# Attention stage: the layer normalisation's last step on ScalarE instead of VectorE

## Chip, cores and metric

One core of one Trainium2 chip runs the whole kernel. The metric is the device time in microseconds (us). The engines are TensorE (PE; PEld is its weight load), VectorE (DVE), ScalarE (ACT), GpSimd (POOL) and SyncE (SP), which issues most DMAs.

## What is computed

The reference, cut to what matters (in shorthand):

```
def _layernorm(x, axis=-1, eps=1e-05): return (x - mean) / sqrt(var + eps)

# attention: x (2, 2048, 512), ctx_1024 (2, 77, 512), 16 heads of 32
Q = (_layernorm(x) @ W_Q + b_Q)   K = ctx @ W_K + b_K   V = ctx @ W_V + b_V
attn = softmax(Q K^T / sqrt(32))  # over the 77 context rows, per head
x = x + (attn V) @ W_O + b_O

# feed-forward: a tree of 255 sigmoid gates, 256 leaves
gate = sigmoid(_layernorm(x) @ Wq.T @ routers.T)
leaf_prob = product of g or 1 - g along the 8 levels of the tree
x = x + (leaf_prob @ leaf_values) @ Wout_w.T + Wout_b
```

## The kernel before

The 4096 rows of x are cut into NT = 32 tiles of 128 rows. x stays in SBUF for the whole kernel (`xs`, read by `tile_of_x(i)`). First weights are loaded, scaled and split into fp16 high and low halves; then an attention loop handles one tile i per iteration, and a feed-forward loop handles pairs of tiles. Instructions are written by hand per engine, one program each, and semaphores join them; `iterations_a` and `iterations_b` give the iterations, some unrolled and some in register loops. Each engine carries out its own list in the order in which it is written.

Attention is a software pipeline. In iteration i four groups g = 0 to 3 (four heads each) of tile i are handled, and other tiles' steps are placed between them:

- PE, per group: `scores` (L464), `probs_T` of the group before (L477), `pv` (L489), and then either half of the query projection of tile i+2 (`q_chunks`, L500 and L504, in g = 0 and 1) or half of the output projection of tile i-2 (`project`, L528, in g = 2 and 3).
- DVE, per group: `row_max` (L828), `less_max` (L836), `probs_low` (L842); in g = 0 and 1 also `inverse_sums` (L851) and `context` (L857) of tile i-1; `residual` (L868) in g = 0; `q_low` (L863) in g = 3.
- ACT, per group: `probs_high` (L1097), `exp` (L1091); `ctx_high` (L1103) in g = 0 and 2, `q_high` (L1076) in g = 3.
- POOL: `ctx_low` (L1257) twice, `x_low` (L1248), `x_bias` (L1252), `rstd_of` (L1242 and L1244).

The layer normalisation of a tile runs ahead of it: `stats(i+5)` (L809) in g = 2 and `aggregate(i+5)` (L815) in g = 3 on DVE put mean and variance into `mv`; `rstd_of(i+5)` on POOL makes `rstd` = (variance + eps) to the power -0.5; in the next iteration, where this tile is i+4, `normalise` (L820) on DVE in g = 1 writes `xn`; `x_high` (L1081) on ACT in g = 2 and `x_low` on POOL split it into fp16 halves `xnh`; SP transposes them by DMA into `xT` (`turn_x`, L320). Queries then go by DMA to DRAM (`q_rows`) and back into `qs` (`stack_queries`, L333 and L338). Iterations -4 to -1 fill the pipeline; `first_scales` holds tile 0's statistics. The feed-forward stage has its own normalisation already in the form that the change brings to attention: `b_rstd_of` on POOL and `b_x_normalise` (L1165) on ACT.

Of the kernel before, what the change touches and what calls it, by code (L numbers as in the profile page):

```python
# [22 lines left out]
ALU = mybir.AluOpType  # L23
ACT = mybir.ActivationFunctionType
# [27 lines left out]
def build(nc, x, ctxT, W_Q, b_Q, b_Qr, W_K, b_K, W_V, b_V, W_O, b_O, Wq, routersT, leafvT, WoutT, Wout_b,  # L52
          eye, eye16, ones_cols, out):
    ctx = ExitStack()
    with ctx:
# [3 lines left out]
        def sem(name):  # L59
            return ctx.enter_context(nc.semaphore(name))  # L60
# [89 lines left out]
        def tile_of_x(i):  # L150
            return xs[:, bass.ds(i * D, D)]
# [24 lines left out]
        qs_in = [sem("qs_in0"), sem("qs_in1")]  # L176
        vd_zero, vd_ones = sem("vd_zero"), sem("vd_ones")
        vd_in = [sem(f"vd_in{b}") for b in range(B)]
        stats_done, aggr_done, veps_done, rstd_done, xn_done, xnh_done, xnl_done, xb_done = (sem(n) for n in (
            "stats_done", "aggr_done", "veps_done", "rstd_done", "xn_done", "xnh_done", "xnl_done", "xb_done"))  # L180
        q_mm, qh_done, ql_done = (sem(n) for n in ("q_mm", "qh_done", "ql_done"))
        s_mm, max_done, sub_done, exp_done, pT_mm, pTh_done, pTl_done, pv_mm = (sem(n) for n in (
            "s_mm", "max_done", "sub_done", "exp_done", "pT_mm", "pTh_done", "pTl_done", "pv_mm"))
# [9 lines left out]
        def wait(eng, s, v):  # L193

            if not isinstance(v, int) or v > 0:
                eng.wait_ge(s, v)
# [493 lines left out]
        def _(dve):  # L690
# [113 lines left out]
            def stats(i):  # L804

                if isinstance(i, int) and i < NT // 2:
                    dve.wait_ge(x_first_in if i < 2 else x_in[i // XQ], 16)
                wait(dve, rstd_done, i)
                nc.vector.bn_stats(st6[:, 0, :], tile_of_x(i)).then_inc(stats_done, 1)  # L809

            def aggregate(i):
# [1 line left out]
                if isinstance(i, int):  # L813
                    wait(dve, stats_done, i + 1)
                nc.vector.bn_aggr(mv[:, 0, :], st6[:, 0, :]).then_inc(aggr_done, 1)  # L815

            def normalise(i):
                wait(dve, rstd_done, i + 1)
                wait(dve, xnl_done, i)
                nc.vector.tensor_scalar(xn[:, 0, :], tile_of_x(i), mv[:, 0, 0:1], rstd[:, 0:1], ALU.subtract,  # L820
                                        ALU.mult).then_inc(xn_done, 1)

            def s_of(g):
                return s_bank(g % 2).rearrange("p (h s) -> p h s", h=HG)
# [46 lines left out]
            def body(i, par, b, b_before):  # L871
                if isinstance(i, int) and i == -4:
                    first_scales()
                    keys_scale()
                    query_weights_low([0, 1])
                    normalise(0)
                    keys_low()
                    query_weights_low([2, 3])
                    query_bias_low()
                    stats(1)  # L880
                    aggregate(1)
                    return
                if isinstance(i, int) and i == NT:
                    residual(i - 3)
                for g in range(NG):
# [34 lines left out]
                        context(i - 1, 1)  # L920
                    if g == 0 and has(i, -3) and not (isinstance(i, int) and i >= NT):
                        residual(i - 3)
                    if g == 1 and has(i, 4):
                        normalise(i + 4)
                    if g == 2 and has(i, 5):
                        stats(i + 5)
                    if isinstance(i, int) and (i, g) == (3, 3):
# [118 lines left out]
        def _(act):  # L1046
# [26 lines left out]
            def q_high(i, par):  # L1073
                wait(act, q_mm, i + 1)
                wait(act, qs_in[1 - par], stacked(i - 1, 1 - par))
                nc.scalar.activation(qh[:, 0], q_bank, ACT.Copy).then_inc(qh_done, 1)  # L1076

            def x_high(i, par):
                wait(act, xn_done, i + 1)
                wait(act, xT_in[par], turned(i - 2, par))  # L1080
                nc.scalar.activation(xnh[:, par, 0, :], xn[:, 0, :], ACT.Copy).then_inc(xnh_done, 1)  # L1081
# [34 lines left out]
            def body(i, par, b, b_before):  # L1116
                for g in range(NG):
# [22 lines left out]
                        probs_high(i - 1, 3)  # L1140
                    if g > 0 and has(i, 0):
                        probs_high(i, g - 1)
                    if g == 2 and has(i, 4):
                        x_high(i + 4, par)
                    if has(i, 0):
# [67 lines left out]
        def _(pool):  # L1213
# [26 lines left out]
            def rstd_of(i):  # L1240
                wait(pool, aggr_done, i + 1)
                nc.gpsimd.tensor_tensor(veps[:, 0:1], mv[:, 0, 1:2], eps[:, 0:1], ALU.add).then_inc(veps_done, 1)  # L1242
                wait(pool, veps_done, i + 1)
                nc.gpsimd.tensor_tensor(rstd[:, 0:1], veps[:, 0:1], mhalf[:, 0:1], ALU.pow).then_inc(rstd_done, 1)  # L1244

            def x_low(i, par):
                wait(pool, xnh_done, i + 1)
# [86 lines left out]
```

## Time and profile before

| | |
|---|---|
| median of 3 timed runs | 512.67 us (509.63, 512.67, 519.3) |
| profiled execution, time | 507.4 us |
| its span, first to last instruction | 505.6 us |
| mean granted clock of TensorE in it | 0.958 |
| attention loop in its steady part | about 130 to 326 us |
| feed-forward | from about 350 us |

The profile is of one execution. Busy shares are over its whole span; a matmul's end is modelled, its start is recorded, and consecutive instructions of one engine can overlap by some hundredths of a microsecond. "[idle before <-releaser]" at the end of a timeline row tells how long the engine was idle and what ended it.

### The profile page before, as it was taken

The numbers are of one execution on the slowest core, as the hardware profiler recorded it, in microseconds if no ns is written. First come the engines' busy times: TensorE is split into PE (matmuls) and PEld (weight loads), VectorE is DVE, ScalarE is ACT, GpSimd is POOL, SyncE is SP. The second block draws the span as 40 slices with busy tenths as digits, with TensorE's granted clock in tenths as the row PEclk, the third lists the DMA queues.
The fourth block names the chain that finished last, engine by engine and source line by source line (L and its number), as shares of the span: only waits on it lengthen the run. The fifth ranks groups of instructions, "written<-read, shape, count | busy, mean of one in ns | idle before, by whom it ended". The sixth has DMA issues, their size and how long they took to land.

```text
span 505.6 us, 14454 instructions
## 1 busy us (share of the span) xinstructions
PE 437.3 (86%) x4986; PEld 340.9 (67%) x4986; DVE 410.5 (81%) x978; ACT 280.8 (56%) x526; POOL 173.2 (34%) x278
## 2 busy tenths in 40 slices
PE   4559578789999999998999999987884989889884
PEld 4248467667888787886888878775553666566552
DVE  0946475588999999999999999889448899899974
ACT  1412473456666767666676666665354765765640
POOL 3262255154454645445445454312111111211200
PEclk9779778799999999999999999999999899999999
DMA  8986479885546455657555547632100121221123
GB/s 256 380 201 170 133 211 281 192 166 115 146 114 165 116 147 130 128 114 133 130 137 134 146 116 154 129 96 54 21 1 0 43 84 42 84 84 57 69 84 124
DMA packets 101793, 64.31 MB, mean 127 GB/s; under 512 B 74925, under 2 KB 91309, under 8 KB 100860
## 3 DMA queue, kind: packets, MB, share of 16 engines
q1 hardware_dynamic: 99544, 55.96, 44.3%
q10 hardware_dynamic: 2212, 7.87, 4.5%
q8 instruction: 22, 0.36, 0.3%
q14 instruction: 15, 0.12, 0.1%
HBM read 29.89 MB, written 17.09 MB: 93 GB/s over the span
## 4 chain that ended last, share of the span: by engine, by line
PE 46%; DVE 20%; DMA 15%; issue 9%; SPq 4%; ACT 4%; DVEq 1%; POOL 0%; ACTq 0%; POOLq 0%
PE bank L528 10%; PE bank L504 10%; PE bank L477 6%; DMA q_rows<-qh 6%; DMA wk_f<-q_rows 5%; PE bank L665 5%; PE bank L635 4%; PE bank L489 4%; DVE wv_f L1016 3%; PE bank L464 2%; SPq L338 2%; DVE st L975 2%; PE bank L621 2%; DVE wk_f L990 2%; DMA wq_f<-in_W_Q 2%
## 5 line engine op out<-in xcount | busy, mean ns | idle before, releaser
L504 PE MATMUL bank<-xT,wq_s 128*128 128x128 f16 x1536 | 104.8, 225 | 0.0
L504 PEld LDWEIGHTS bank<-xT,wq_s 128*128 128x128 f16 x1536 | 96.1, 101 | 0.6 <-issue 0.3
L528 PE MATMUL bank<-wo_s,v_room 128*128 128x512 f16 x384 | 93.1, 379 | 2.5 <-DMA v_room<-cxh 1.8
L1257 POOL TENSOR_TENSOR cxh<-cx,cxh 128x256 f16<-128x256 f32 x64 | 43.1, 673 | 149.6 <-ACT cxh L1103 149.5
L1097 ACT ACTIVATE pT<-bank 103x384 f16<-103x384 f32 x128 | 62.6, 489 | 55.9 <-PE bank L477 55.3
L1091 ACT ACTIVATE pr<-df,dq 128x308 f32<-128x308 f32 x128 | 70.5, 551 | 34.2 <-DVE df L836 33.6
L477 PE MATMUL bank<-ident,pr 128*103 128x128 f32 x384 | 73.5, 302 | 12.9 <-ACT pr L1091 10.4
L842 DVE TENSOR_TENSOR pT<-bank,pT 103x384 f16<-103x384 f32 x128 | 69.9, 546 | 15.3 <-ACT pT L1097 15.2
L828 DVE TENSOR_REDUCE mx<-bank 128x4 f32<-128x308 f32 x128 | 60.2, 471 | 22.0 <-PE bank L464 21.8
L836 DVE TENSOR_TENSOR df<-bank,mx 128x308 f32<-128x308 f32 x128 | 60.3, 471 | 4.2
L489 PE MATMUL bank<-vd,pT 103*128 103x66 f16 x1152 | 57.8, 197 | 5.9 <-issue 5.9
L477 PEld LDWEIGHTS bank<-ident,pr 128*103 128x103 f32 x384 | 49.0, 175 | 15.4 <-ACT pr L1091 12.1
L489 PEld LDWEIGHTS bank<-vd,pT 103*128 103x128 f16 x1152 | 54.0, 100 | 7.8 <-issue 6.1
L528 PEld LDWEIGHTS bank<-wo_s,v_room 128*128 128x128 f16 x384 | 33.2, 97 | 34.6 <-issue 2.7
L665 PE MATMUL bank<-lv_s,v_room 128*128 128x512 f16 x192 | 44.9, 385 | 12.3 <-DVE v_room L1003 12.3
L1248 POOL TENSOR_TENSOR xnh<-xn,xnh 128x512 f16<-128x512 f32 x32 | 37.0, 1156 | 33.3 <-ACT xnh L1081 33.3
L464 PEld LDWEIGHTS bank<-ks,wk_f 96*128 96x128 f16 x512 | 31.8, 99 | 17.9 <-DMA wk_f<-q_rows 3.5
L464 PE MATMUL bank<-ks,wk_f 96*128 96x77 f16 x512 | 40.1, 201 | 2.8 <-DMA wk_f<-q_rows 2.8
L665 PEld LDWEIGHTS bank<-lv_s,v_room 128*128 128x128 f16 x192 | 17.8, 99 | 35.5 <-DVE v_room L1003 9.7
L1252 POOL TENSOR_TENSOR xs<-xs,bo_r 128x512 f32 (+1 forms) x32 | 40.8, 1278 | 0.0
L1103 ACT ACTIVATE cxh<-cx 128x256 f16<-128x256 f32 x64 | 26.6, 416 | 19.1 <-DVE cx L857 19.1
L500 PE MATMUL bank<-bias_room 128*128 128x128 f16 x128 | 28.9, 226 | 6.2 <-DMA xT<-xnh 6.2
(108 smaller groups left out, 664.8 us busy)
## 6 DMA issues: line engine op xcount, KB each, us to landing
wk_f<-q_rows SPq DMA_DIRECT2D x96, 128.0 KB, 2.5
q_rows<-qh SPq DMA_DIRECT2D x32, 256.0 KB, 2.3
out_x<-wk_f SPq DMA_DIRECT2D x15, 512.0 KB, 2.6
xs<-in_x ACTq DMA_DIRECT2D x6, 1024.0 KB, 6.3
wk_f<-in_W_K SPq DMA_DIRECT2D x4, 256.0 KB, 4.3
wq_f<-in_W_Q SPq DMA_DIRECT2D x1, 1024.0 KB, 8.5
xs<-in_x SPq DMA_DIRECT2D x2, 512.0 KB, 9.8
wv_f<-in_W_V SPq DMA_DIRECT2D x1, 1024.0 KB, 11.3
```

The costliest lines, as they stand in the source:

```text
L464: mm = nc.tensor.matmul(s_bank(n2(g))[:, r * S:(r + 1) * S], qs[0:3 * DK, par, r, g, :], ks[0:3 * DK, r, g, b, :], start=True, stop=True)
L477: mm = nc.tensor.transpose(pT_bank(n2(g))[:, c * P:(c + 1) * P], pr[:, n2(g), c * CR:(c + 1) * CR], ident[:])
L489: mm = nc.tensor.matmul(o_bank(g // 2)[:, at:at + 2 * VW], pT[0:CR, n2(g), a, c * P:(c + 1) * P], vd[0:CR, c, b, w, g, :, :], start=(g % 2 ...
L504: mm = nc.tensor.matmul(q_bank[:, m * P:(m + 1) * P], wq_s[:, w, k, m * P:(m + 1) * P], xT[:, par, at:at + P], start=False, stop=(n == 2 a ...
L528: mm = nc.tensor.matmul(out_bank, cxT[par][:, at:at + P], wo_s[:, w, k, :], start=(k == a == w == 0), stop=(k == KC - 1 and w == 1))
L665: mm = nc.tensor.matmul(bank[:, at_bank + t, :], lT[:, at:at + P], lv_s[:, w, c, :], start=(c == a == w == 0), stop=(c == LC - 1 and w == 1))
L828: nc.vector.tensor_reduce(mx[:, g % 2, :], s_of(g), AX_X, ALU.max).then_inc(max_done, 1)
L836: nc.vector.tensor_tensor(df[:, g % 2, :].rearrange("p (h s) -> p h s", h=HG), s_of(g), mx[:, g % 2, :].unsqueeze(2).to_broadcast([P, HG, ...
L842: nc.vector.tensor_tensor(pT[0:CR, g % 2, 1, :], pT_bank(g % 2), pT[0:CR, g % 2, 0, :], ALU.subtract).then_inc(pTl_done, 1)
L1091: nc.scalar.activation(pr[:, g % 2, 0:GS], df[:, g % 2, :], ACT.Exp, scale=dq[:, DQ_EXP:DQ_EXP + 1]).then_inc(exp_done, 1)
L1097: nc.scalar.activation(pT[0:CR, g % 2, 0, :], pT_bank(g % 2), ACT.Copy).then_inc(pTh_done, 1)
L1257: nc.gpsimd.tensor_tensor(cxh[:, par, 1, cols], cx[:, cols], cxh[:, par, 0, cols], ALU.subtract).then_inc(cxl_done, 1)
```

## The change

The step `normalise` moves from DVE's list to ACT's, at the same iteration and group. On DVE it subtracted the mean and multiplied by rstd. On ACT it is one Identity activation with rstd as the scale column and minus mean times rstd as the bias column. POOL makes that bias with two more operations on one column in `rstd_of`, counted by a new semaphore `shift_done`, two counts a tile. `stats(i)` on DVE now waits for the second of the tile before, instead of for rstd, since `mv` is read by the first of the two.

```diff
--- before.py
+++ after.py
@@ -176,8 +176,8 @@
         qs_in = [sem("qs_in0"), sem("qs_in1")]
         vd_zero, vd_ones = sem("vd_zero"), sem("vd_ones")
         vd_in = [sem(f"vd_in{b}") for b in range(B)]
-        stats_done, aggr_done, veps_done, rstd_done, xn_done, xnh_done, xnl_done, xb_done = (sem(n) for n in (
-            "stats_done", "aggr_done", "veps_done", "rstd_done", "xn_done", "xnh_done", "xnl_done", "xb_done"))
+        stats_done, aggr_done, veps_done, rstd_done, shift_done, xn_done, xnh_done, xnl_done, xb_done = (sem(n) for n in (
+            "stats_done", "aggr_done", "veps_done", "rstd_done", "shift_done", "xn_done", "xnh_done", "xnl_done", "xb_done"))
         q_mm, qh_done, ql_done = (sem(n) for n in ("q_mm", "qh_done", "ql_done"))
         s_mm, max_done, sub_done, exp_done, pT_mm, pTh_done, pTl_done, pv_mm = (sem(n) for n in (
             "s_mm", "max_done", "sub_done", "exp_done", "pT_mm", "pTh_done", "pTl_done", "pv_mm"))
@@ -805,7 +805,7 @@
 
                 if isinstance(i, int) and i < NT // 2:
                     dve.wait_ge(x_first_in if i < 2 else x_in[i // XQ], 16)
-                wait(dve, rstd_done, i)
+                wait(dve, shift_done, 2 * i)
                 nc.vector.bn_stats(st6[:, 0, :], tile_of_x(i)).then_inc(stats_done, 1)
 
             def aggregate(i):
@@ -813,12 +813,6 @@
                 if isinstance(i, int):
                     wait(dve, stats_done, i + 1)
                 nc.vector.bn_aggr(mv[:, 0, :], st6[:, 0, :]).then_inc(aggr_done, 1)
-
-            def normalise(i):
-                wait(dve, rstd_done, i + 1)
-                wait(dve, xnl_done, i)
-                nc.vector.tensor_scalar(xn[:, 0, :], tile_of_x(i), mv[:, 0, 0:1], rstd[:, 0:1], ALU.subtract,
-                                        ALU.mult).then_inc(xn_done, 1)
 
             def s_of(g):
                 return s_bank(g % 2).rearrange("p (h s) -> p h s", h=HG)
@@ -873,7 +867,6 @@
                     first_scales()
                     keys_scale()
                     query_weights_low([0, 1])
-                    normalise(0)
                     keys_low()
                     query_weights_low([2, 3])
                     query_bias_low()
@@ -920,8 +913,6 @@
                         context(i - 1, 1)
                     if g == 0 and has(i, -3) and not (isinstance(i, int) and i >= NT):
                         residual(i - 3)
-                    if g == 1 and has(i, 4):
-                        normalise(i + 4)
                     if g == 2 and has(i, 5):
                         stats(i + 5)
                     if isinstance(i, int) and (i, g) == (3, 3):
@@ -1074,6 +1065,12 @@
                 wait(act, q_mm, i + 1)
                 wait(act, qs_in[1 - par], stacked(i - 1, 1 - par))
                 nc.scalar.activation(qh[:, 0], q_bank, ACT.Copy).then_inc(qh_done, 1)
+
+            def normalise(i):
+                wait(act, shift_done, 2 * i + 2)
+                wait(act, xnl_done, i)
+                nc.scalar.activation(xn[:, 0, :], tile_of_x(i), ACT.Identity, bias=shift[:, 1, 0:1],
+                                     scale=rstd[:, 0:1]).then_inc(xn_done, 1)
 
             def x_high(i, par):
                 wait(act, xn_done, i + 1)
@@ -1140,6 +1137,8 @@
                         probs_high(i - 1, 3)
                     if g > 0 and has(i, 0):
                         probs_high(i, g - 1)
+                    if g == 1 and has(i, 4):
+                        normalise(i + 4)
                     if g == 2 and has(i, 4):
                         x_high(i + 4, par)
                     if has(i, 0):
@@ -1242,6 +1241,10 @@
                 nc.gpsimd.tensor_tensor(veps[:, 0:1], mv[:, 0, 1:2], eps[:, 0:1], ALU.add).then_inc(veps_done, 1)
                 wait(pool, veps_done, i + 1)
                 nc.gpsimd.tensor_tensor(rstd[:, 0:1], veps[:, 0:1], mhalf[:, 0:1], ALU.pow).then_inc(rstd_done, 1)
+                wait(pool, rstd_done, i + 1)
+                nc.gpsimd.tensor_tensor(shift[:, 0, 0:1], mv[:, 0, 0:1], rstd[:, 0:1], ALU.mult).then_inc(shift_done, 1)
+                wait(pool, shift_done, 2 * i + 1)
+                nc.gpsimd.tensor_tensor(shift[:, 1, 0:1], zero[:, 0:1], shift[:, 0, 0:1], ALU.subtract).then_inc(shift_done, 1)
 
             def x_low(i, par):
                 wait(pool, xnh_done, i + 1)
```

On ACT, in the register loop over the tiles, group g = 1 of an iteration: L1097 is `probs_high`, L1091 `exp`, L1103 `ctx_high`; L196 and ISA rows are register work for waits and addresses. Before, from the end of g = 0 to the `probs_high` of g = 2:

```order
L1103 ACTIVATE cxh<-cx 128x256
L1097 ACTIVATE pT<-bank 103x384
L196 REGISTER_ALU
L1091 ACTIVATE pr<-df,dq 128x308
L196 REGISTER_ALU
L1103 ACTIVATE cxh<-cx 128x256
L1097 ACTIVATE pT<-bank 103x384
```

And now, where L1072 is the new `normalise`, L1094 `probs_high`, L1088 `exp` and L1100 `ctx_high`:

```order
L1100 ACTIVATE cxh<-cx 128x256
L1094 ACTIVATE pT<-bank 103x384
L196 ISA
L1072 ISA
L1072 ACTIVATE xn<-xs,shift,rstd 128x512
L196 REGISTER_ALU
L1088 ACTIVATE pr<-df,dq 128x308
L196 REGISTER_ALU
L1100 ACTIVATE cxh<-cx 128x256
L1094 ACTIVATE pT<-bank 103x384
```

The normalise and two register instructions now stand between the high half of group 0's probabilities and group 1's exponential.

On POOL, one iteration of the same loop, before:

```order
L1257 TENSOR_TENSOR cxh<-cx,cxh 128x256
L196 REGISTER_ALU
L1257 TENSOR_TENSOR cxh<-cx,cxh 128x256
L196 REGISTER_ALU
L1248 TENSOR_TENSOR xnh<-xn,xnh 128x512
L1252 ISA
L1252 TENSOR_TENSOR xs<-xs,bo_r 128x512
L196 REGISTER_ALU
L1242 TENSOR_TENSOR veps<-mv,eps 128x1
L1244 TENSOR_TENSOR rstd<-veps,mhalf 128x1
```

And its end now, with the next iteration's first context half:

```order
L1241 TENSOR_TENSOR veps<-mv,eps 128x1
L1243 TENSOR_TENSOR rstd<-veps,mhalf 128x1
L1245 TENSOR_TENSOR shift<-mv,rstd 128x1
L196 ISA
L1247 TENSOR_TENSOR shift<-zero,shift 128x1
L196 ISA
L1260 TENSOR_TENSOR cxh<-cx,cxh 128x256
```

Two one-column operations follow rstd, ahead of the next iteration's `ctx_low` (L1257 before, L1260 now).

## Rows read from the trace of the kernel before

**Rows 1.** Busy time, share of the span and instructions of each engine, from the page.

```profile
PE 437.3 (86%) x4986; PEld 340.9 (67%) x4986; DVE 410.5 (81%) x978; ACT 280.8 (56%) x526; POOL 173.2 (34%) x278
```

**Rows 2.** Windows: length, then busy us and instructions by engine; clock, DMA share, GB/s.

```profile
128.00:137.00 9.00, 9.00 (x136) 7.53 (x134) 8.84 (x23) 6.10 (x13) 4.42 (x6) 1.00 0.54 136
...
227.00:236.00 9.00, 7.47 (x103) 5.89 (x102) 8.31 (x22) 5.13 (x12) 4.31 (x6) 1.00 0.72 120
...
317.00:326.00 9.00, 9.00 (x131) 7.40 (x130) 8.04 (x19) 6.08 (x13) 3.72 (x4) 1.00 0.66 119
```

**Rows 3.** Timeline, PE, one tile: start us, us, engine, line, operation, count.

```profile
200.64 0.31 PE L464 MATMUL bank<-ks,wk_f 96*128 96x77 f16 x4
...
205.00 0.31 PE L464 MATMUL bank<-ks,wk_f 96*128 96x77 f16 x4
205.15 0.55 PE L477 MATMUL bank<-ident,pr 128*103 128x128 f32 x3
...
207.26 0.30 PE L464 MATMUL bank<-ks,wk_f 96*128 96x77 f16 x4
207.40 0.55 PE L477 MATMUL bank<-ident,pr 128*103 128x128 f32 x3
...
208.06 1.46 PE L528 MATMUL bank<-wo_s,v_room 128*128 128x512 f16 x6
...
209.36 0.31 PE L464 MATMUL bank<-ks,wk_f 96*128 96x77 f16 x4
```

**Rows 4.** Timeline, ACT and DVE around group g=1 of the same tile.

```profile
205.73 0.49 ACT L1097 ACTIVATE pT<-bank 103x384 f16<-103x384 f32 x1 [0.21 <-PE bank L477]
...
206.13 0.43 DVE L836 TENSOR_TENSOR df<-bank,mx 128x308 f32<-128x308 f32 x1
...
206.60 0.55 ACT L1091 ACTIVATE pr<-df,dq 128x308 f32<-128x308 f32 x1 [0.38 <-DVE df L836]
...
207.28 0.54 DVE L820 TENSOR_SCALAR xn<-xs,mv,rstd 128x512 f32 x1
...
207.73 0.47 DVE L828 TENSOR_REDUCE mx<-bank 128x4 f32<-128x308 f32 x1
```

**Rows 5.** Waits of 120 to 340 us; then timeline, g=2 of a disturbed tile.

```profile
PE bank L477 <- ACT pr L1091: 1.0, 3, 0.6
...
227.65 0.55 ACT L1091 ACTIVATE pr<-df,dq 128x308 f32<-128x308 f32 x1 [0.24 <-DVE df L836]
...
228.25 0.58 PE L477 MATMUL bank<-ident,pr 128*103 128x128 f32 x3 [0.18 <-ACT pr L1091]
```

**Rows 6.** Durations (min/median/max ns) of lines 1165 and 820; timeline, ACT, feed-forward.

```profile
L1165 ACT ACTIVATE xn<-xs,bv_room x32: 797/800/814, 351.6 to 478.6; 128x512 f32<-128x512 f32 x20, 128x512 f32 x12
...
L820 DVE TENSOR_SCALAR xn<-xs,mv,rstd x32: 534/537/547, 20.1 to 315.5; 128x512 f32 x20, 128x512 f32<-128x512 f32 x12
...
425.46 1.52 ACT L1165 ACTIVATE xn<-xs,bv_room 128x512 f32 x2 [0.27 <-POOL bv_room L1298]
```

**Rows 7.** Timeline, GpSimd: rstd, its next work, and a shift operation of feed-forward.

```profile
202.97 0.55 POOL L1244 TENSOR_TENSOR rstd<-veps,mhalf 128x1 f32<-128x1 f32 x1
...
205.60 0.67 POOL L1257 TENSOR_TENSOR cxh<-cx,cxh 128x256 f16<-128x256 f32 x1 [2.09 <-ACT cxh L1103]
...
346.54 0.20 POOL L1296 TENSOR_TENSOR bv_room<-mv,bv_room 128x2 f32<-128x2 f32 x1
```

**Rows 8.** Start: timeline, chain (start us, us, what) and DMA issues (median landing us).

```profile
21.30 0.62 ACT L1081 ACTIVATE xnh<-xn 128x512 f16<-128x512 f32 x1
...
23.31 6.90 DMA xT<-xnh
...
xT<-xnh SPq DMA_TRANSPOSE x32, 3.1
...
96.73 6.71 DMA wk_f<-q_rows
```

**Rows 9.** Timeline: the only load of ScalarE's function table.

```profile
2.53 1.28 ACT L1059 ACT_TABLE_LOAD   x1 [2.53 <-issue]
```

## The prediction

> **What bounds the kernel now.** I read the page's first line, then the busy time by stretches, then the order of time inside one tile. VectorE (DVE) is busy 81% of the span, TensorE (PE) 86%, ScalarE (ACT) 56% [rows 1]. The change takes work from DVE, so the question is whether DVE or PE sets the pace where that work lies. In the attention stage both look full: of the 22 windows of 9 us from 128 to 326 us, 20 show PE busy for 9.00 of 9.00 us, and DVE 8.84 in the first of them; first and last stand in [rows 2]. The exception to see is 227:236, where PE drops to 7.47 and DVE stays at 8.31 [rows 2]. Shares can't part two full engines, so I look at starts of PE's instructions in one tile [rows 3]. The scores of group g=3 start at 200.64 and again at 209.36: a tile costs 8.72 us. Between them each group costs 2.26 us when it carries half of a query projection (205.00 to 207.26) and 2.10 with half of an output projection (207.26 to 209.36). In the second, scores to transposes is 0.14 us, and from the first of six 512-column matmuls (208.06) to the next scores 1.30 us, 0.217 each, back to back. No PE row there names a wait. So PE's own instruction stream sets 8.72, and DVE, with some 0.15 us to spare in 9, is a close second that PE doesn't wait for.
>
> Before some 128 us it is another matter: queries go to DRAM and back, and the chain runs through landings such as 6.71 us from 96.73 [rows 8]. DVE's normalise isn't on it. The feed-forward stage has no edit.
>
> **The change, part by part.** *Removed:* 32 tensor_scalar on DVE, 537 ns each [rows 6], 17.2 us of busy time. In a tile it starts at 207.28 and the next DVE instruction, the row maximum of g=2, at 207.73 [rows 4], so it occupies 0.45 us of DVE's order. What is late next: that row maximum needs the scores of 207.26, which take 0.30 us, to about 207.57. It can start at most 0.15 us sooner, and PE doesn't wait for it. Gain in a steady tile: 0. The cover is PE's own work; were it gone, the gain would be 0.45 us a tile.
>
> *Added on GpSimd:* two 128x1 operations. The nearest rows are the same two operations of the feed-forward stage on 128x2, 0.20 us with about 0.27 from start to start [rows 7], so 0.54 us a tile. rstd starts at 202.97 and ends at 203.52; the shift would be there by about 204.1. GpSimd's next work, the low half of the context, starts at 205.60 after an idle time of 2.09 us [rows 7]; the new reader on ACT comes at 206.1. DVE's statistics, which now wait for the second shift instead of rstd, come in g=2, microseconds later. Cost: 0, covered by GpSimd's idle time; without it 0.54 us a tile on the context's transfer.
>
> *Added on ACT:* 32 activations with scale and bias read from columns. The feed-forward stage has exactly this form: two of them take 1.52 us, each 800 ns, so 0.72 us from start to start and an overlap of 0.08 to 0.10 with the next [rows 6]. It stands in g=1 between the high half of the probabilities (205.73) and the exponential (206.60, which waits for DVE's difference that starts at 206.13) [rows 4]. Behind the first, of 0.49 us less the overlap, the normalise can start at 206.11; the exponential follows at 206.82 instead of 206.60, and ends 0.55 later at 207.37 instead of 207.15. PE's transposes, which read it, start at 207.40 [rows 3]. How long after the end of an exponential can they start? Where they do wait, it ended at 228.20 and they started at 228.25 [rows 5]. So 207.42 instead of 207.40: the slack of 0.25 us is used up to the last hundredths. PE late by 0.02 to 0.03, and as its weight load no longer hides fully behind the scores, another 0.02: I take 0.045 us a tile. Over 180 us of full PE, about 21 tiles, that is +0.9 us. Behind the exponential on ACT stands the high half of the context, which starts at 207.40 anyway when DVE's product is there; the next x_high reads xn two microseconds later. So nothing else moves.
> Bounds: a pitch like the nearest cheaper row, the copy of 0.62 us [rows 8] less 0.10, would let the exponential start at 206.63, cost 0. With no overlap at all, 0.80, it would end at 207.46 and PE be 0.12 late, 21 x 0.12 = +2.5 us.
> The Trainium skill, "ScalarE: Activation LUTs", section "Rules for kernel authors", speaks against this edit: it wants additions and multiplications on VectorE. This trace agrees in duration, 537 ns against 800 [rows 6], 0.26 us more in total work per tile. By the rule alone the sum would be 32 x 0.26 = +8.4 us (a rival below); by the rows, 0.9.
>
> *Start.* Tile 0's normalise leaves DVE's queue (20.1 us) and comes behind all weight scalings on ACT. The copy that starts at 21.30 [rows 8] is then behind the normalise, +0.71. It feeds the transposing transfer of 23.31, which took 6.90 us to land where the median of that transfer is 3.1 [rows 8]: it stood behind loads in full DMA queues. If that queue sets the landing, the 0.71 is hidden; if not, the whole start is 0.7 later. Nearest to the first, as 6.90 is more than twice 3.1: +0.2, bounds 0 and +0.7. For tiles 1 to 3 DVE waited for rstd and now doesn't, while x_low and the bias addition on GpSimd come up to a microsecond later; their transfers wait for other things in SP's queue.
>
> *Disturbed tiles.* Around 210 to 245 us the gates' low halves load DVE. There the exponential of g=2 waited 0.24 for DVE, and PE 0.18 for it [rows 5]. Without the normalise DVE would be there 0.45 earlier, but ACT's x_high then lets the exponential start only some 0.15 sooner. With neighbours I take -0.3, bounds 0 and -1.5.
>
> Sum: 0.9 + 0.2 - 0.3 = +0.8 us. The profiled execution took 507.4 us (span 505.6 and 1.8 around it), so 508.2. The three timed runs have a median of 512.67 (509.63 to 519.3), 5.3 above the profiled one; the change of +0.8 applies to it alike: 513.5 us.
>
> **Rivals.**
> *DVE is the real bound.* For it: 8.84 of 9.00 us busy, and PE's ends are modelled. Against it: PE's starts are at its own pitch. If it held, 28 tiles less 0.45 each, -12.6: about 500 us. Chance 0.05.
> *The freed DVE lets held-up tiles catch up.* In 227:236 PE is 1.53 us short of full [rows 2], in the neighbouring windows less, and PE waited for exponentials 3 times for 1.0 us in 220 us [rows 5]. At best that and some of the start return: -2 to -4, 509 to 511. Chance 0.12.
> *The exponential behind the normalise sets PE's pace* (the other side). Place: group g=1 of each tile on ACT. The price is whatever the normalise's pitch exceeds 0.70 us. At 0.80 it is +2.5 to +3.4 over 21 to 28 tiles. More comes if ACT's register instructions (shown in the order above) can't run under the probabilities' copy: +0.1 a tile again. That gives 515 to 518, within 2%. Chance 0.15. It decides for slower only from 10.3/28 = 0.37 us a tile, a pitch near 1.1 us, or if the startup's +0.7 and a shifted round trip of the queries join it: 0.07 more, at 525. A function table switch, 1.28 us each [rows 9], would do it at once, at two a tile (+70 us), but that load is the only one, and the same Identity form runs between exponentials at 351.6 us [rows 6] without another; I give it 0.01.
> *The longer form counts in full*: xn's time lies on one serial path of the tile, from statistics to projection, and each tile pays 0.80 - 0.54 = 0.26 us [rows 6]; 32 x 0.26 = +8.4, or 521 us. Against it: xn is ready in g=1 and its reader x_high comes in g=2. Chance 0.02.
> This is what the rule of the Trainium skill ("ScalarE: Activation LUTs") would make of it.
> *It does nothing that can be seen*, -1.5 to +2: 0.58, my forecast.
>
> **Numbers.** 2% of 512.67 is 10.3 us, about what a measurement of this kernel can tell from no change. Faster by more: 0.05. Slower by more: 0.08. Within: 0.87. The range for the time takes in both small rivals and the spread of the runs themselves, whose median of few may move by some microseconds: 507 to 520. The forecast's own mechanism spans 512 to 515 on the same median.
>
> **What would show it.** In the profile after: DVE's share down by 3 to 4 points of the span (17 us), ACT's up by 5 (26 us), and the tile's pitch between 8.72 and 8.80. The new ACTIVATE near 800 ns. In g=1 the exponential begins straight after it with no idle time, and PE's transposes 0.05 after its end. GpSimd's shift operations 0.20 each, nobody waiting for them but at the start. In a steady tile DVE gets 0.3 to 0.45 us of idle time that ends on PE's scores. I am wrong if the pitch falls below 8.65 (PE was waiting for DVE), or above 8.85 (ACT's chain is longer than the sum), or if the first scores start over a microsecond later than 44.3 us.

## The result, and the profile after

| | before | after |
|---|---|---|
| median | 511.18 us (506.73 to 519.3, 20 runs) | 507.98 us (500.81 to 514.17, 20 runs) |
| profiled execution, span | 505.6 us | 501.4 us |

The ratio is 0.990 (95% interval 0.986 to 0.994): 1% faster, within the 2% that I had called likely, but on the other side of my +0.8 us. Ratios here and below leave out executions that ran disturbed, as far as they could be told apart, while medians are over all runs.

The page's first line, as [rows 1], then the stretches of [rows 2] (length, then busy us and instructions of PE, PEld, DVE, ACT, POOL; clock, DMA share, GB/s):

```profile
PE 437.0 (87%) x4986; PEld 340.4 (68%) x4986; DVE 400.7 (80%) x946; ACT 300.6 (60%) x558; POOL 185.7 (37%) x342
```

```profile
128.00:137.00 9.00, 9.00 (x131) 7.39 (x129) 8.55 (x22) 6.69 (x14) 5.05 (x10) 1.00 0.53 134
...
227.00:236.00 9.00, 8.63 (x122) 7.02 (x120) 8.45 (x21) 6.18 (x13) 4.61 (x7) 1.00 0.75 134
...
317.00:326.00 9.00, 9.00 (x135) 7.53 (x132) 7.95 (x20) 5.70 (x12) 1.41 (x3) 1.00 0.62 125
```

DVE lost 9.8 us of busy time (410.5 to 400.7) and ACT gained 19.8. I had said 17 and 26: busy time counts the overlap of neighbours once, and where an engine now waits between two instructions they overlap no more. (With the overlaps of the rows, 0.54 - 0.09 - 0.08 and 0.80 - 0.10 - 0.10 us a tile, my estimate is 12 and 19.) What the reader is to see is the second block: in the steady stretches PE is again busy for 9.00 of 9.00 us, with DVE at 8.55 instead of 8.84. DVE got its room and PE didn't use it. The timeline of one steady tile, group g=1, the places of [rows 3, 4] (start us, us, engine, line, operation):

```profile
200.67 0.31 PE L464 MATMUL bank<-ks,wk_f 96*128 96x77 f16 x4
...
201.40 0.49 ACT L1094 ACTIVATE pT<-bank 103x384 f16<-103x384 f32 x1 [0.21 <-PE bank L477]
...
201.79 0.80 ACT L1072 ACTIVATE xn<-xs,shift,rstd 128x512 f32 x1
201.80 0.43 DVE L830 TENSOR_TENSOR df<-bank,mx 128x308 f32<-128x308 f32 x1
...
202.49 0.54 ACT L1088 ACTIVATE pr<-df,dq 128x308 f32<-128x308 f32 x1
...
202.93 0.31 PE L464 MATMUL bank<-ks,wk_f 96*128 96x77 f16 x4
...
203.09 0.57 PE L477 MATMUL bank<-ident,pr 128*103 128x128 f32 x3
...
203.27 0.48 DVE L822 TENSOR_REDUCE mx<-bank 128x4 f32<-128x308 f32 x1 [0.24 <-PE bank L464]
...
205.07 0.31 PE L464 MATMUL bank<-ks,wk_f 96*128 96x77 f16 x4
```

The normalise starts 0.39 behind the high half, the exponential 0.70 behind the normalise with no idle time, and PE's transposes 0.06 after its end at 203.03. The transposes start 0.16 behind their group's scores instead of 0.14, the rest of the group takes 1.98 instead of 1.96, and scores to scores is 2.14 us (202.93 to 205.07) where it was 2.10. The tile's pitch, from g=0 to g=0, is 8.76 us:

```profile
163.38 0.31 PE L464 MATMUL bank<-ks,wk_f 96*128 96x77 f16 x4
...
172.14 0.30 PE L464 MATMUL bank<-ks,wk_f 96*128 96x77 f16 x4
```

DVE's row maximum of g=2 now waits 0.24 us for PE's scores. All of this is as forecast, the price of 0.04 us a tile too. So the gain comes from somewhere else. I compared where tiles start. From tile 8 to the end of the span the changed kernel takes 0.4 us more (501.4 - 137.05 = 364.35, against 505.6 - 141.62 = 363.98). Tile 8's scores start at 137.05 us instead of 141.62. In these two executions the whole difference is made while the pipeline fills: the changed kernel starts tile 1 3.6 us earlier (58.16 against 61.71), keeps 3.3 to 3.7 up to tile 5 and has 4.6 at tile 8. Tile 8's first scores before, and after:

```profile
141.62 0.30 PE L464 MATMUL bank<-ks,wk_f 96*128 96x77 f16 x4
```

```profile
137.05 0.30 PE L464 MATMUL bank<-ks,wk_f 96*128 96x77 f16 x4
```

The first scores start 0.73 us later than before, 45.04 against 44.31; more of this in the part on the prediction. The first step in which the changed kernel gains is TensorE's wait for the value columns, which SyncE moves into `vd` by six small transfers (L362) for PE's first `pv` (L489). The profile names no releaser of that wait ("issue"). Timeline of before, then of after; "xs<-in_x" on ACT's queue is the load of the fourth chunk of x, 1 MB:

```profile
52.97 1.69 SPq L362 DMA_DIRECT2D vd<-v_room  x2
...
54.51 0.36 ACTq L1085 DMA_DIRECT2D xs<-in_x  x1
...
59.74 0.66 PE L489 MATMUL bank<-vd,pT 103*128 103x66 f16 x9 [5.92 <-issue]
```

```profile
53.27 1.68 SPq L362 DMA_DIRECT2D vd<-v_room  x2
...
55.25 0.36 ACTq L1082 DMA_DIRECT2D xs<-in_x  x1
...
57.09 0.43 PE L489 MATMUL bank<-vd,pT 103*128 103x66 f16 x9 [2.53 <-issue]
```

Before, the load is issued 0.15 us ahead of the end of the last column issue (54.66) and PE stands idle for 5.92 us; after, 0.30 us behind it (54.95) and the idle time is 2.53. The windows of these microseconds, before and then after, show the DMA side and the granted clock (0.50 is the level of 1.2 GHz, 1.00 that of 2.4 GHz):

```profile
57.00:58.00 1.00, 0.00 (x0) 0.00 (x0) 0.00 (x0) 0.00 (x0) 0.31 (x1) 0.50 0.99 412
58.00:59.00 1.00, 0.00 (x0) 0.00 (x0) 0.00 (x0) 0.00 (x0) 0.00 (x0) 0.50 0.91 365
...
60.00:61.00 1.00, 1.00 (x15) 1.00 (x13) 0.31 (x1) 0.00 (x0) 0.00 (x0) 0.50 0.00 0
```

```profile
57.00:58.00 1.00, 0.91 (x20) 0.93 (x21) 0.29 (x1) 0.00 (x0) 1.00 (x1) 1.00 0.84 319
58.00:59.00 1.00, 0.47 (x14) 0.33 (x11) 0.97 (x4) 0.76 (x2) 0.20 (x2) 1.00 1.01 426
...
60.00:61.00 1.00, 1.00 (x15) 0.94 (x14) 0.75 (x4) 1.00 (x3) 0.56 (x2) 0.50 0.31 119
```

In before the queues move 412 and 365 GB/s, the load, while PE waits, and the clock falls to its lower level in that idle time. In after the same burst comes when PE already runs at 1.00; there the clock falls to 0.50 from 59 to 62 us. That PE waits for the columns and not for something else, the packets of SyncE's queue (q1) support. Packets, MB and share of the 16 DMA engines, in before from 59.0 to 59.8 us, just ahead of PE's start at 59.74:

```profile
q1 hardware_dynamic: 25, 0.00, 2.1%
```

78 more come from 58 to 59 us, among the load's. In after the last ones are seen from 56.0 to 56.6 us, 75 packets, and none from 56.6 to 58.0; PE starts at 57.09.

### The profile page after: what moved, and what is told of

The parts are those of the page before. It is cut to its first block, busy times and chain, and to the rows that moved or that the text cites. A ratio compares the mean times of both kernels' runs of the same rounds, so it can differ in the third digit from the quotient of the medians.

```text
span 501.4 us, 14578 instructions
## 1 busy us (share of the span) xinstructions
PE 437.0 (87%) x4986; PEld 340.4 (68%) x4986; DVE 400.7 (80%) x946; ACT 300.6 (60%) x558; POOL 185.7 (37%) x342
## 4 chain that ended last, share of the span: by engine, by line
PE 60%; DVE 16%; DMA 9%; issue 6%; ACT 3%; SPq 3%; POOL 1%; DVEq 0%; ACTq 0%; POOLq 0%
PE bank L528 14%; PE bank L504 14%; PE bank L477 8%; PE bank L489 6%; PE bank L665 5%; PE bank L635 4%; DMA wk_f<-q_rows 3%; PE bank L464 3%; DVE wv_f L1007 3%; DMA q_rows<-qh 2%; DVE wk_f L981 2%; DMA wq_f<-in_W_Q 2%; DVE st L966 2%; PE bank L621 2%; ACT ks L1170 1%
## 5 line engine op out<-in xcount | busy, mean ns | idle before, releaser
L528 PE MATMUL bank<-wo_s,v_room 128*128 128x512 f16 x384 | 94.8, 384 | 3.2 <-DMA v_room<-cxh 2.5
L1094 ACT ACTIVATE pT<-bank 103x384 f16<-103x384 f32 x128 | 62.7, 490 | 54.6 <-PE bank L477 54.2
L1260 POOL TENSOR_TENSOR cxh<-cx,cxh 128x256 f16<-128x256 f32 x64 | 43.0, 672 | 132.8 <-ACT cxh L1100 132.8
L1088 ACT ACTIVATE pr<-df,dq 128x308 f32<-128x308 f32 x128 | 70.1, 547 | 20.4 <-DVE df L830 19.9
L489 PE MATMUL bank<-vd,pT 103*128 103x66 f16 x1152 | 57.3, 196 | 2.5 <-issue 2.5
L489 PEld LDWEIGHTS bank<-vd,pT 103*128 103x128 f16 x1152 | 53.5, 99 | 4.4 <-issue 2.7
L1251 POOL TENSOR_TENSOR xnh<-xn,xnh 128x512 f16<-128x512 f32 x32 | 37.1, 1159 | 32.4 <-ACT xnh L1078 32.4
L1295 POOL TENSOR_TENSOR veps<-mv,eps 128x2 f32<-128x2 f32 x16 | 3.1, 196 | 90.3 <-DVE mv L974 90.3
L1100 ACT ACTIVATE cxh<-cx 128x256 f16<-128x256 f32 x64 | 26.6, 416 | 14.9 <-DVE cx L851 14.3
```

The lines of the kernel that those rows point to most:

```text
L489: mm = nc.tensor.matmul(o_bank(g // 2)[:, at:at + 2 * VW], pT[0:CR, n2(g), a, c * P:(c + 1) * P], vd[0:CR, c, b, w, g, :, :], start=(g % 2 ...
L528: mm = nc.tensor.matmul(out_bank, cxT[par][:, at:at + P], wo_s[:, w, k, :], start=(k == a == w == 0), stop=(k == KC - 1 and w == 1))
L1088: nc.scalar.activation(pr[:, g % 2, 0:GS], df[:, g % 2, :], ACT.Exp, scale=dq[:, DQ_EXP:DQ_EXP + 1]).then_inc(exp_done, 1)
L1094: nc.scalar.activation(pT[0:CR, g % 2, 0, :], pT_bank(g % 2), ACT.Copy).then_inc(pTh_done, 1)
L1260: nc.gpsimd.tensor_tensor(cxh[:, par, 1, cols], cx[:, cols], cxh[:, par, 0, cols], ALU.subtract).then_inc(cxl_done, 1)
```

## The experiments

The first theory (A): the gain is that race, a 1 MB load that gets ahead of a small transfer or not, and has nothing to do with DVE. The rival (B): DVE's freed time in the tiles around the gates' split. The first four runs part them.

**Only tiles 0 to 7, and only tiles 8 to 31.**

```diff
+        def on_act(t):
+            first = isinstance(t, int) and t < 8
+            return first is True                   # False in the second kernel
 ...
-                    if g == 1 and has(i, 4):
+                    if g == 1 and has(i, 4) and on_act(i + 4):
                         normalise(i + 4)
```

By the same test VectorE keeps the normalise of the other tiles, and GpSimd makes the bias column for these tiles only.

> The change for tiles 0 to 7 only (iterations -4 to 3); tiles 8 to 31 are normalised by VectorE as before. Theory A (the gain of the change is made while the pipeline fills, the tiles behind it pay 0.045 us each): 1.0 to 1.4 us faster than the full change where it is compared from tile 8 on, so some 1% to 1.2% faster than the kernel before; loop tiles at a pitch of 8.72 us. Theory B (the gain comes from VectorE's slack in the tiles around the gates' split, 210 to 245 us): within 0.2% of the kernel before.

> The reverse: tiles 0 to 7 as before, tiles 8 to 31 with the change. Theory A: pitch 8.76 to 8.77 us in the loop tiles, the tiles at 210 to 245 us up to 0.8 us shorter in all, the whole within 0.2% of the kernel before. Theory B: 1% faster.

Measured: the first 0.9996 (0.996 to 1.003), the second 0.998 (0.994 to 1.002). B has fallen, since the second isn't faster by 1%. But A's forecast for the first, 1.0% to 1.2% faster, failed too. Its profiled execution has the idle time of 6.06 us, the load being issued ahead of the last column's end: the same instructions as in the changed kernel and the other outcome. The pitches are 8.72 and 8.76 us, as expected of either.

**The load moved, in both kernels.** Behind `q_high` in the kernel before; ahead of `x_high` in the changed one.

```diff
                         q_high(i + 2, par)
+                        if isinstance(i, int) and i == 0:
+                            more_x(3)              # before_load_late
```

```diff
                     if g == 2 and has(i, 4):
+                        if isinstance(i, int) and i == 0:
+                            more_x(3)              # after_load_early
                         x_high(i + 4, par)
```

> The kernel before; only the load of the fourth chunk of x (1 MB, issued by ScalarE at iteration 0, g=3, 54.5 us) comes behind q_high of the same group, so behind the last of SyncE's six small transfers of the value columns instead of 0.14 us ahead of its end. Theory A1 (the load in the DMA queues holds back the last column transfer, for which TensorE stood idle 5.92 us): TensorE's idle time there falls to 2.5 to 3.5 us and the kernel is 0.5% to 0.9% faster. Theory A2 (the start's gain has another cause, or is a chance of the one profiled execution): idle time stays near 5.9 and the time is the same.

> The changed kernel; only the load of the fourth chunk of x is issued earlier, ahead of x_high in g=2 of iteration 0 (54.6 instead of 55.25 us), so ahead of the last column transfer again. Theory A1: TensorE's idle time ahead of its first pv matmuls goes from 2.5 back to 5 to 6 us and most of the gain of the change is lost: within 0.3% of the kernel before. Theory A2: as fast as the changed kernel, 1% under the kernel before.

Measured: 0.992 (0.987 to 0.997) for the first, as theory A1 said, and 1.006 (1.002 to 1.010) for the second. That has A1's direction and more than its size: A1 had it within 0.3% of the kernel before, with 5 to 6 us of idle time, and it had 6.28. The rows of TensorE's first pv, of the one and of the other:

```profile
57.51 0.44 PE L489 MATMUL bank<-vd,pT 103*128 103x66 f16 x9 [2.88 <-issue]
```

```profile
61.40 0.66 PE L489 MATMUL bank<-vd,pT 103*128 103x66 f16 x9 [6.28 <-issue]
```

So one load's place by under a microsecond moves 3 us of TensorE's idle time, with the change and without it, and by the ratios the sign of the difference. But the first kernel's 12 times reach from 503.03 to 518.13 us, its median of 507.67 is 1.7 below that of before, and its mean over all 12 is 509.2 against 509.5. A saving here isn't kept in every execution.

**The load out of the way for good.** It comes behind the exponential of the same group, which PE's first pv precedes.

```diff
                         exp(i, g)
+                    if isinstance(i, int) and (i, g) == (0, 3):
+                        more_x(3)
```

> The kernel before, with the load of the fourth chunk of x behind the exponential of iteration 0, g=3, which needs TensorE's first pv to be over: the load can't stand ahead of the columns in any execution. Theory A1: idle time of TensorE 2.5 to 3 us in each execution, 0.8% to 1.2% faster than the kernel before, and as fast as or faster than the changed kernel. Rival (the gain belongs to VectorE's relief): no more than 0.3% faster.

> The changed kernel with the same late load. Theory A1: the change itself is then worth nothing or a little less: 0 to +1 us beside the kernel before with the late load (steady tiles +0.9, tiles at the gates' split -0.8, first scores +0.7). Rival: the change still gains 0.6% to 1% on that kernel.

> The changed kernel with the late load, and the normalise moved on ScalarE from g=1, ahead of the exponential, to g=0, behind the exponential and ahead of ctx_high, where ScalarE waits for VectorE and TensorE. My theory of the 0.045 us (the exponential of g=1 starts behind the normalise and ends at TensorE's transposes): pitch of the loop tiles back from 8.76 to 8.72, 0.9 us under the changed kernel with the late load, the fastest of the four. Rival (any 0.7 us more on ScalarE costs the tile): pitch 8.76 or more.

> The changed kernel unaltered, beside the next three on one chip. Theory A1 (a race of the fourth x load with the last column transfer, which the change shifts by some 0.4 us): mostly the quick form, TensorE idle some 2.5 us ahead of its first pv, 0.4% to 1.2% under the kernel before. If the gain was chance of the first runs: the same as before within 0.3%.

Measured: 1.001 (0.998 to 1.005), 0.999 (0.995 to 1.003), 1.002 (0.999 to 1.006), and the unaltered changed kernel 0.9998 (0.996 to 1.003). This was the study's turn. The idle time at the first pv is short, as said (2.92, 3.34, 3.32 us), and nothing is gained: in the first of the three kernels tile 1 takes 13.86 us from scores to scores instead of 11.68, with the load issued at 61.56 instead of 54.51 us. That it meets the next transfers there is my reading; no run shows it by itself. With the normalise in g=0 the pitch is 8.72 again, as forecast, but the kernel isn't the fastest of the four: its median of 511.49 us is the highest. And the changed kernel itself has lost its gain, with 6.16 us of idle time in its profiled execution. A1 explains where an execution loses its first 3 us. That the saving lasts to the end in every placement of the load was wrong.

**Nearly all of six loads left out** (theory C: the spread of the executions, the first ratio with it, is how the loads meet the small transfers).

```diff
-                act.dma_start(xs[:, q * XQ * D:(q + 1) * XQ * D], x_v[q]).then_inc(x_in[q], 16)
+                act.wait_ge(x_zero, 1)             # memset of xs on GpSimd, at the start
+                act.dma_start(xs[:, q * XQ * D:q * XQ * D + 64], x_v[q, :, 0:64]).then_inc(x_in[q], 16)
```

> The kernel before, leaving out nearly all of six loads of x: of chunks 2 to 7 (tiles 8 to 31) only 64 of 2048 columns are loaded, the rest is zero from a memset on GpSimd while it waits in the first 18 us. Theory C (the executions differ, and the first comparison of the change too, by how the six 1 MB loads meet the small transfers of the start, up to 130 us): the spread of the runs falls from some 2.7 us to under 1.5, and tile 8's scores start by 132 us instead of 137 to 147. Rival (the spread has another cause): spread and start of tile 8 as before.

> The changed kernel with the same loads left out. Theory C: without the loads the change is worth what my sum said: 0 to +1.5 us beside the kernel before with the same omission (steady tiles +0.9, the first scores +0.7, tiles at the gates' split -0.8). Rival D (the change has a real gain of its own in the start, from VectorE's freed time): 2 to 5 us faster than that kernel.

> As the one before, and the normalise on ScalarE stands in g=0 behind the exponential instead of in g=1 ahead of it. Expected: pitch of the loop tiles 8.72 instead of 8.76 and 0.9 us less in all; the spread being small here it can be seen.

| without the loads | median | lowest to highest |
|---|---|---|
| kernel before | 499.55 us | 498.4 to 502.75 (7 runs) |
| changed | 499.99 us | 497.92 to 501.07 (6) |
| changed, normalise in g=0 | 498.75 us | 494.93 to 501.99 (6) |
| before with its loads, same chip | 510.84 us | 505.08 to 515.34 (17) |

The two kernels are level, +0.4 us in the medians and +0.1 in the means, where I had expected 0 to +1.5. With 7 and 6 runs a difference of up to some 1.5 us either way would not show (my estimate from their spread), so D, 2 to 5 us, has fallen, and a gain of 1 us hasn't. The 0.9 us of the normalise in g=0 can't be told from nothing either, though its pitch is 8.72. The standard deviation is 1.4 and 1.1 us in the first two kernels and 2.4 in the third, against 3.5 with the loads on this chip and 2.0 to 3.0 for the kernel before in the other comparisons: smaller, but my "under 1.5" holds for two of the three. The loads cost 11 us in the medians. In the profiled executions tile 8 starts at 135.11 and 131.17 us, against 141.62 with the loads; I had said 132. These two executions took 502.75 and 497.92 us. They differ by 4.8 us, as much as those of the first comparison, and the kernels are level all the same: one profiled execution of each can't tell what a change is worth in the start. Issues and their median time to landing from 40 to 130 us (KB each), before and without the loads:

```profile
wk_f<-q_rows SPq DMA_DIRECT2D x21, 128.0 KB, 3.8
```

```profile
wk_f<-q_rows SPq DMA_DIRECT2D x25, 128.0 KB, 2.6
```

The queries' way back from DRAM, which the chain of the start runs through, lands in 3.8 us beside the loads and in 2.6 without. Over the profiled executions with the loads in or near their old places this median lies between 2.7 and 4.0 us, over the four without them between 2.5 and 2.6.

**The price on ScalarE doubled.** One more activation, ahead of the normalise:

```diff
+                nc.scalar.activation(extra[:], xs[:, bass.ds(i * D, 320)], ACT.Identity, bias=shift[:, 1, 0:1],
+                                     scale=rstd[:, 0:1]).then_inc(extra_done, 1)
                 nc.scalar.activation(xn[:, 0, :], tile_of_x(i), ACT.Identity, bias=shift[:, 1, 0:1],
```

> The changed kernel with the loads left out, and ahead of each normalise one more activation of the same form on 320 columns into a room that nobody reads, some 0.64 us long, 0.55 from start to start. If the exponential behind the normalise sets TensorE's pace (its slack was used up to the last hundredths), each tile pays nearly all of it: pitch 9.25 to 9.35 us. Rival (ScalarE, busy 60%, has room): pitch under 8.9.

```profile
176.15 0.64 ACT L1076 ACTIVATE extra<-xs,shift,rstd 128x320 f16 x1
176.70 0.80 ACT L1078 ACTIVATE xn<-xs,shift,rstd 128x512 f32 x1
177.40 0.54 ACT L1095 ACTIVATE pr<-df,dq 128x308 f32<-128x308 f32 x1
```

```profile
168.69 0.57 PE L480 MATMUL bank<-ident,pr 128*103 128x128 f32 x3 [0.40 <-ACT pr L1095]
```

These are rows of two tiles. The pitch is 9.31 us, that is 8.76 and the 0.55 from start to start. The whole kernel takes 510.8 us (506.46 to 514.5, 8 runs), 10.8 more. So every tenth added at this place counts in full: ScalarE is 60% busy and has no room here. PE's wait for the exponential can be seen in the last row, 0.40 us.

**Loads spread over later tiles, and the change again.**

```diff
-            for i in range(-4, 4):
+            for i in range(-4, 8):
-                    if isinstance(i, int) and i in (0, 1, 2) and g in (1, 3):
-                        more_x(2 * i + 2 + g // 2)
+                    if isinstance(i, int) and (i, g) in LOADS:     # {(0,1):2, (3,1):3, (4,1):4, (5,1):5, (5,3):6, (6,1):7}
+                        more_x(LOADS[i, g])
```

Not shown: the register loop starts at iteration 8, and the two weight loads move from iteration 3 to 16.

> The kernel before with nothing left out; four more iterations (4 to 7) are written out instead of looped, and the large loads on ScalarE's queue are spread: x chunk 2 as before at iteration 0, chunks 3 to 7 at iterations 3 to 6, the two weight loads at iteration 16. If the place of the loads costs the 10 us: 6 to 10 us faster (ratio 0.980 to 0.988). If their bytes do: within 2 us of the kernel before.

> The changed kernel with the same spread loads. If the change is worth nothing but its sum: -0.5 to +1.5 us beside the kernel before with spread loads. If it has a gain of its own in the start: 2 to 5 us faster than that.

> The changed kernel with spread loads and the normalise in g=0 behind the exponential. Pitch of the loop tiles 8.72, some 0.9 us less than with the normalise in g=1; the fastest complete kernel of this study, 0.976 to 0.986 of the kernel before.

> The changed kernel unaltered, a third comparison. If the change has a gain of its own in the start: ratio 0.990 to 0.995. If that was the chance of the loads: 0.997 to 1.003.

Measured: 1.017 (1.012 to 1.022), 1.013 (1.007 to 1.019), 1.011 (1.004 to 1.017), and the changed kernel 1.001 (0.997 to 1.006). My forecast of 6 to 10 us less was wrong by its sign: the medians are 517.39, 516.12 and 514.9 us, against 509.59. The changed kernel is 1.3 us under the kernel before, with the normalise in g=0 it is 1.2 lower again; both are within the spread, and the second, which I had called the fastest complete kernel of the study, is 1.1% slower than the kernel before. In the tiles that now carry the loads TensorE waits for the queries, once as long as this:

```profile
128.30 0.44 PE L465 MATMUL bank<-ks,wk_f 96*128 96x77 f16 x4 [8.14 <-DMA wk_f<-q_rows]
```

That tile took 17.56 us. Not all of the loss lies there: from tile 16 to tile 20, where the two weight loads now stand, the three profiled executions took 40.21, 40.79 and 38.96 us, against 38.16 before. So 1 MB loads hold up the queries' round trip in the new places too. That in the old places several loads shared waits that were there anyway is a guess, and what the four more written-out iterations cost by themselves wasn't measured.

**A fourth comparison, and the best place for the normalise.**

```diff
                         exp(i, g)
+                    if g == 0 and has(i, 4):
+                        normalise(i + 4)           # instead of in g = 1, ahead of exp
```

> The changed kernel unaltered, a fourth comparison. If the change is worth nothing visible: 0.996 to 1.004. If it has a gain of its own on some chips: 0.988 to 0.994 again.

> The changed kernel, all loads as they are, with the normalise on ScalarE in g=0 behind the exponential. Pitch of the steady tiles 8.72 instead of 8.76, worth 0.9 us, which the spread of the executions (2.5 to 3 us) may hide: 0.995 to 1.001 of the kernel before.

The changed kernel: 0.994 (0.991 to 0.997), medians 507.34 against 510.58. Its profiled execution has the short idle time, 2.54 us. With the normalise in g=0: 1.002 (0.992 to 1.012), median 511.14. The steady tile has its old pitch:

```profile
165.59 0.30 PE L464 MATMUL bank<-ks,wk_f 96*128 96x77 f16 x4
...
167.13 0.55 ACT L1088 ACTIVATE pr<-df,dq 128x308 f32<-128x308 f32 x1 [0.33 <-DVE df L830]
167.59 0.80 ACT L1072 ACTIVATE xn<-xs,shift,rstd 128x512 f32 x1
...
169.43 0.55 ACT L1088 ACTIVATE pr<-df,dq 128x308 f32<-128x308 f32 x1 [0.37 <-DVE df L830]
```

Tile to tile is 8.72 us (165.59 to 174.30), since the exponential of g=1 at 169.43 waits for DVE again, for 0.37 us, and not for the normalise. The 0.9 us that this is worth can't be seen in the kernel's time, and no version beat both kernels.

## Why the prediction was right and wrong

*What bounds a steady tile*: right. DVE at 98% busy was no bound. Given 0.3 us of room in 9 it left PE's starts where they were or later, in every run.

*The added activation*: right in duration (804 ns, forecast 800) and in effect (8.76 us, forecast 8.72 + 0.045 = 8.765). The slack of 0.25 us, read from three rows, and the doubled price that came out in full, show the mechanism. The page "ScalarE: Activation LUTs" of the Trainium skill, section "What ACT_TABLE_LOAD costs", gives an activation with a column for its bias as 280 ns + 0.833 ns per element, and 93 ns for each column operand, an estimate of 799 ns here with two of them; the trace agrees with 804. The advice for VectorE in its section "Rules for kernel authors", +8.4 us by my sum, didn't come true: the trace shows +0.04 a tile.

*GpSimd's two operations*: right, 191 ns each at the median, and nobody waits for them in the loop. In the fill ScalarE waited for the second one 3 times for 7.4 us and VectorE twice for 5.4:

```profile
  POOL shift L1247: 7.4, 3
```

Before, VectorE's normalise waited for rstd twice, for 2.8 us. That the longer waits cost nothing isn't shown by itself; tile 0's transfer lands at the same time, as the next part says.

*The start*: this is the step that failed. I put "+0.2, bounds 0 and +0.7" there, from the one transposing transfer that the change delays. Its part was right: the transfer is issued at 24.07 instead of 23.31 and lands at 30.24 instead of 30.21, its wait in the queue hiding the 0.76 (the chain of after: start us, us, what):

```profile
24.07 6.17 DMA xT<-xnh
```

The first scores start 0.73 us later all the same, 45.04 against 44.31, for a reason that the sum hadn't: TensorE's granted clock. The projection starts at 30.35 and 30.38 us at the lower level in both. In before the clock is at 1.00 from 33 us on, in after only from 35 to 36, and ScalarE's copy of the first queries follows (the chain of before, then of after):

```profile
34.70 0.61 ACT qh L1076
```

```profile
35.79 0.61 ACT qh L1067
```

In further profiled executions, of kernels with the change and without, the clock rose between 33 and 38 us and the first scores started between 44.18 and 47.48 us, so the "first scores +0.7" of my later expectations was no price of the change.

But the term was mis-sized as a whole: in the two profiled executions tile 8 starts 4.6 us earlier, of which 3.4 are TensorE's idle time ahead of its first pv (5.92 us before, 2.53 after). The change moves ScalarE's and TensorE's instructions of the start by some tenths of a microsecond against SyncE's, and ScalarE issues the large loads, which my sum had not as a step at all. I had counted a spread of the runs, and not that an edit can tilt it. Nor is the 4.6 the change's own: the unaltered changed kernel, profiled four times, starts tile 8 between 137.05 and 144.18 us (table below). Against a spread of 7 us, "bounds 0 and +0.7" was no bound.

*Disturbed tiles*: neither shown nor refuted. From tile 16 to tile 20 the profiled executions took 38.16 us before and 37.01 after. Five executions with VectorE's normalise there, that of before among them, lie between 36.69 and 38.25 us (mean 37.6), eight with the change between 36.73 and 37.74 (mean 37.1). The means differ by 0.5 us, which fits -0.3 and is less than either kind scatters.

*The time itself*: 513.5 us was forecast and 507.98 measured, inside the range only because that took in the spread. Of the 5.5 us, 1.5 are the kernel before, whose median over 20 runs is 511.18 and not the 512.67 of three.

*How much of the gain is the change's?* The four comparisons, with one profiled execution of the changed kernel each:

| comparison | ratio | medians, changed and before | idle time at the first pv | tile 8 starts | from there to the end |
|---|---|---|---|---|---|
| first | 0.990 (0.986 to 0.994) | 507.98, 511.18 us | 2.53 us | 137.05 us | 364.35 us |
| second | 0.9998 (0.996 to 1.003) | 509.49, 509.87 | 6.16 | 144.18 | 365.22 |
| third | 1.001 (0.997 to 1.006) | 509.88, 509.59 | 6.28 | 141.24 | 366.16 |
| fourth | 0.994 (0.991 to 0.997) | 507.34, 510.58 | 2.54 | 139.58 | 365.42 |

Weighted by their intervals the ratios give 0.996, some 2 us. But the first interval doesn't meet the second and third: it holds the spread inside one comparison and not what differs from one comparison to the next, so it can't be trusted to the tenth of a per cent, and the mean of four is uncertain by more than its parts say. Where the kernel was fast, its profiled execution had the short idle time; where it was level, the long one. Each is one execution of a dozen or more, so that is a hint and no proof. Shown is that without the loads no gain of 2 us is left (499.55 and 499.99 us), and that one load's place moves TensorE's idle time by 3 us and, by the ratios, the time by 0.6% to 0.8% in either direction. Open remains what decides the race on a given chip or day, and whether the mean gain of some 2 us would hold over many.

## What to carry to other kernels

Before pricing a move between engines, measure the slack at the new place from the rows (what it ends at, what waits for it), since a busy share says nothing: here 0.25 us of slack hid all but 0.04 us of the activation, and taking work from an engine that was busy for 98% of the time gained nothing. When an edit touches an engine that also issues large transfers, its start-up is a step of the sum, with bounds as wide as the executions' spread there. A difference of 1% that no steady stretch shows deserves a second comparison and an experiment without the suspected disturbance, however narrow its interval is.

## What the hardware showed that I had not expected

- A 1 MB load on one engine's DMA queue holds back small transfers of another's: TensorE's idle time was 5.1 to 6.3 us in the profiled executions that issued it ahead of the end of the last small one's issue or level with it (0.02 us behind at most), and 2.5 to 3.7 where it came behind, by as little as 0.05 us (0.8 to 1.2 us with the load cut to 64 columns).
- Six such loads cost 11 us of a kernel whose fill takes some 130, and 8 us more when five of them stand in iterations 3 to 6 and two weight loads in iteration 16, with four more iterations written out.
- The granted clock took part: it was 0.50 from 57 to 67 us in before, and 1.00 until 59 and again from 63 in after; in the first projection it rose between 33 and 38 us in one execution or another. What the first alone costs wasn't measured.
- Behind an activation with two column operands, of 804 ns, the next starts after 0.70 to 0.71 us in every tile from the fifth on, and after 0.72 behind those of 800 ns in the feed-forward stage. In the first four tiles, where the next reads its result, it starts after 0.83 to 0.85 in the profile after.
